# A graph attention layer with residual and norm: one product moved by a slot in the planned order, and the last chunk's residual and norm moved to VectorE

## The chip, the core and the metric

The kernel runs on one core of a Trainium2 chip, in one launch. The metric is the device time of an execution in microseconds (us), lower is better; it is compared as a median over several runs.

The engines are named as in the profile: PE is TensorE (PE for matmuls, PEld for weight loads), DVE is VectorE, ACT is ScalarE, POOL is GpSimd, SP is SyncE, which here only issues DMAs. A name with a q behind it is the engine's queue.

## What is computed

Eight graphs of 1500 nodes with 64 features each. Each has its own 0/1 adjacency matrix `a` of 1500 by 1500, drawn with a density of 0.0053. One layer of masked attention with 4 heads of 16 features, then bias, relu, the residual and a layer norm without learned factors:

```python
feats   = einsum('bnf,hfo->bhno', x, kernel)
f_self  = einsum('bnf,hfd->hbnd', x, attention_kernel)
f_other = einsum('bnf,hfd->hbdn', x, attention_kernel_2)
scores  = einsum('hbnd,hbdm->hbnm', f_self, f_other)
masked  = a * scores
masked  = where(masked >= 0, masked, 0.2 * masked) / sqrt(16)
masked  = masked + where(a == 0, -1e9, 0)
attn    = softmax(masked, axis=-1) * where(a == 0, 0, 1)
out     = relu(einsum('bhnm,bhmo->bhno', attn, feats) + bias)
return layernorm(x + out, eps=1e-5)      # over the 64 features
```

All inputs and the output are float32.

## The kernel before

**Tiling.** A graph has 12 tiles of 128 nodes (the last has 92). Four tiles of queries make a chunk, so there are 3 chunks in a graph and 24 chunks in all; the third chunk of a graph is 476 wide in place of 512. For each chunk the program goes over 24 steps `u`: key tile `u // 2`, and in it two heads in each step. PE makes the transposed raw scores of a step (two matmuls at L935, with the mask added by two more at L933, except in the steps of `POOL_STEPS`, in which POOL adds the mask afterwards at L432). ACT runs a leaky relu out of PSUM (Prelu, L590), and once for each key tile, so every two steps, an Exp of both steps in place (L547). PE then multiplies the probabilities with the values (`attend`, L863), three key tiles behind (`LAG`).

`scores` in PSUM is double buffered by steps: PE may make the scores of step `u` once the Prelu of step `u - 2` has read its half. `exps` holds 8 steps.

**The tops.** The softmax needs an upper bound of each row. For the next chunk, PE makes the raw scores of a query tile and a head in the other orientation (`raw_scores`, L838) into the PSUM tensor `turn`, and DVE takes masked maxima of them. `turn` has two parts, each with one buffer: the wide part of 1024 columns (`top_wide`: two matmuls, read by DVE at L623), and the narrow part of 476 columns (`top_narrow`: one matmul, read at L632). A chunk has 16 pairs of these. A product in the wide part waits for the last read of the wide part (`wide_read`), one in the narrow part for the last read of the narrow part (`narrow_read`).

**Other users of `turn`.** The factors of the next graph are made in the first chunk of each graph from the second on, in two halves: `q_k` (four passes over `x_t` at L798, in the wide part), which DVE copies to `part1` as bf16 (L688) and subtracts from the product to give `rest` (L691, two instructions). POOL then splits `rest` further (`split`), once both halves are there. `x_t`, `values`, `finish` (the four transposes of the attended chunk, L832, in the narrow part) and `shifts` also use it.

**What sets the order.** Each engine has its own list in program order, and waits on semaphores. The order of the products in `turn` and of their reads by DVE comes from one table, `uses`, that a small planner fills: a chunk has 36 slots, three to a key tile. In PE's program slot `3*mt` lies behind the first step of key tile `mt`, slot `3*mt + 1` behind its second step and ahead of `attend`, and slot `3*mt + 2` behind `attend`. `Q_K_AT` (L162) gives the slots of the two halves of `q_k`. `own_uses` collects these; `top_slots` then lays the tops into the slots around them: it counts off DVE's assumed cost of what is fixed (`VE_WORK`), and puts no wide top into the slots of a fixed product and the one behind (`held`, L190). `uses` is read by PE (`produce_in_slots`) and by DVE (L754 to L776), so both see the same order.

**The end of a chunk.** For chunk `k - 1`, DVE empties `attended` (L672), PE transposes it (L832), DVE divides by the sums (`finish`, L701 to L705), POOL adds the bias, takes the relu and adds the residual (`add_residual`, L474, L478, L482), DVE takes mean and variance (`statistics`, L714, L718), POOL makes `rstd` by a power of -0.5 and scales the four tiles (`norm`, L487, L489, L494), and SP stores them. For all chunks but the last this lies beside the steps of the next chunk. For the last chunk it stands alone behind everything.

Of the kernel before, what the change touches and what calls it, by code (L numbers as in the profile page):

```python
# [5 lines left out]
def graph_attention_resnorm(nc: bass.Bass, x: bass.AP, adj: bass.AP, w_value: bass.AP, w_self: bass.AP,  # L6
                            w_other: bass.AP, bias: bass.AP, out: bass.AP):
    F32, BF16 = mybir.dt.float32, mybir.dt.bfloat16
    ALU, ACT = mybir.AluOpType, mybir.ActivationFunctionType

    GRAPHS, N, F = x.shape
    HEADS, _, D = w_value.shape
    TILE = 128
    TILES = -(-N // TILE)
    CT = 4
    CHUNK = CT * TILE
    CPG = TILES // CT
    CHUNKS = GRAPHS * CPG
# [8 lines left out]
    SLOPE, SCALE, EPS = 0.2, D ** -0.5, 1e-5  # L27
# [10 lines left out]
    with ctx:  # L38
        def sb(name, shape, dt=F32):
            return ctx.enter_context(nc.sbuf_tensor(name, shape, dt))  # L40

        def sem(name):
            return ctx.enter_context(nc.semaphore(name))
# [5 lines left out]
        bias_row = sb("bias_row", [TILE, F])  # L49
        own_head = sb("own_head", [128, HEADS], BF16)  # L50
        minus_half = sb("minus_half", [TILE, CT])
# [3 lines left out]
        residual = sb("residual", [TILE, CT, F])  # L55
# [27 lines left out]
        hidden = sb("hidden", [TILE, CT, F])  # L83
        stats = sb("stats", [TILE, CT, 6])
        moments = sb("moments", [TILE, CT, 2])
        var_eps = sb("var_eps", [TILE, CT])
        rstd = sb("rstd", [TILE, CT])
        normed = sb("normed", [TILE, CT, F])
# [14 lines left out]
        residual_landed = sem("residual_landed")  # L103
        stacks_landed = [sem(f"stacks_landed{h}") for h in range(HEADS)]
        shifts_landed = sem("shifts_landed")
        out_landed = sem("out_landed")
# [13 lines left out]
        narrow_read = sem("narrow_read")  # L120
# [20 lines left out]
        stats_ready = sem("stats_ready")  # L141
        rstd_step = sem("rstd_step")
        normed_ready = sem("normed_ready")

        PAIRS = TILES // 4
        wide = turn[:, 0:2, :]
# [3 lines left out]
        def in_pairs(of, a):  # L150
            return of[:, a * PADDED // 2:(a + 1) * PADDED // 2].rearrange("p (q b n) -> p b q n", q=PAIRS, b=2)

        def first_q_k(a):

            return (wide if a == 0 else scores[:, 0])[:, :, 0:PAIRS * TILE].rearrange("p b (q n) -> p b q n", n=TILE)
# [3 lines left out]

        X_T_AT, Q_K_AT, VALUES_AT, FINISH_AT, SHIFTS_AT, SUMS_AT = 15, (3, 13), 15, 10, 28, 8  # L162
        STATISTICS_AT = 29

        HOLD = 2
# [55 lines left out]
        use_no = {}  # L221
# [13 lines left out]
        def width(k):  # L235

            return CHUNK if k % CPG < CPG - 1 else N - (CPG - 1) * CHUNK
# [10 lines left out]
        def chunk_loads(k):  # L248

            return k + 1 + (k + 1) // CPG  # L250
# [29 lines left out]
        def _(sp):  # L280
# [32 lines left out]
                                 ).then_inc(residual_landed, 16)  # L313

            def store_chunk(k):
                sp.wait_ge(normed_ready, k + 1)
                n0, whole = k % CPG * CHUNK, width(k) // TILE
                sp.dma_start(out[k // CPG, n0:n0 + whole * TILE, :].rearrange("(t p) f -> p t f", p=TILE),
                             normed[:, 0:whole, :]).then_inc(out_landed, 16)
                if whole < CT:  # L320
                    sp.dma_start(out[k // CPG, n0 + whole * TILE:N, :], normed[0:LAST, whole, :]
                                 ).then_inc(out_landed, 16)
# [29 lines left out]
            for k in range(CHUNKS):  # L352
# [22 lines left out]
                if k > 0:  # L375
                    store_chunk(k - 1)
# [10 lines left out]
        def _(gp):  # L387
# [21 lines left out]
            def copy_own_head(p):  # L409
                gp.tensor_scalar(k_stack[PARTS:ROWS, p], own_head[PARTS:ROWS, :].rearrange(  # L410
                    "r (h a) -> r h a", a=1).to_broadcast([3 * HEADS, HEADS, N]), 0.0, 1.0, ALU.add, ALU.mult
                                 ).then_inc(consts_gp, 1)
                gp.wait_ge(consts_gp, 11 + p)
# [22 lines left out]
            def split(g):  # L436
                if g == 1:
                    gp.wait_ge(part1_ready, 4)
                    gp.tensor_tensor(rest[:, :], rest[:, :], part1[:, :], ALU.subtract).then_inc(first_rest, 1)
                    gp.wait_ge(first_rest, 3)  # L440
                else:
                    gp.wait_ge(wide_read, use_no["q_k", (g, 1)])
                gp.tensor_scalar(part2[:, :], rest[:, :], 0.0, 1.0, ALU.add, ALU.mult).then_inc(part2_ready, 1)
                gp.wait_ge(part2_ready, g + 2)
                gp.tensor_tensor(part3[:, :], rest[:, :], part2[:, :], ALU.subtract).then_inc(part3_ready, 1)
# [24 lines left out]
            def add_residual(k):  # L470
                if k == 0:
                    gp.wait_ge(bias_in, 16)
                gp.wait_ge(narrow_read, use_no["finish", k])
                gp.tensor_tensor(hidden[:, :, :], hidden[:, :, :],  # L474
                                 bias_row[:, :].rearrange("p (a f) -> p a f", a=1).to_broadcast([TILE, CT, F]),
                                 ALU.add).then_inc(hidden_step, 1)
                gp.wait_ge(hidden_step, 2 * k + 1)
                gp.tensor_scalar(hidden[:, :, :], hidden[:, :, :], 0.0, 1.0, ALU.max,  # L478
                                 ALU.mult).then_inc(hidden_step, 1)
                gp.wait_ge(hidden_step, 2 * k + 2)  # L480
                gp.wait_ge(residual_landed, 16 * chunk_loads(k))
                gp.tensor_tensor(hidden[:, :, :], hidden[:, :, :], residual[:, :, :],  # L482
                                 ALU.add).then_inc(hidden_ready, 1)

            def norm(k):
                gp.wait_ge(stats_ready, k + 1)
                gp.tensor_scalar(var_eps[:, :], moments[:, :, 1], EPS, 1.0, ALU.add, ALU.mult).then_inc(rstd_step, 1)  # L487
                gp.wait_ge(rstd_step, 2 * k + 1)
                gp.tensor_tensor(rstd[:, :], var_eps[:, :], minus_half[:, :], ALU.pow).then_inc(rstd_step, 1)  # L489
                gp.wait_ge(rstd_step, 2 * k + 2)  # L490
                if k > 0:
                    gp.wait_ge(out_landed, 16 * chunk_loads(k - 1))
                for t in range(CT):
                    last = gp.tensor_scalar(normed[:, t, :], hidden[:, t, :], moments[:, t, 0:1], rstd[:, t:t + 1],  # L494
                                            ALU.subtract, ALU.mult)
                last.then_inc(normed_ready, 1)

            copy_own_head(0)
            gp.wait_ge(padded, 3)

# [10 lines left out]
            for k in range(CHUNKS):  # L511
                gp.wait_ge(mask_turned[k % 2], 16 * CT * (k // 2 + 1))
                for u in range(STEPS):
# [9 lines left out]
                        make_shift(k + 1)  # L523
                    if u == SPLIT_AT and k % CPG == 0 and 2 <= k // CPG + 1 < GRAPHS:
                        split(k // CPG + 1)
            add_residual(CHUNKS - 1)
            norm(CHUNKS - 1)

        @block.scalar
        def _(act):  # L530
# [67 lines left out]
        def _(ve):  # L598
# [96 lines left out]
            def finish(k):  # L695
                ve.wait_ge(narrow_full, use_no["finish", k])
                if k > 0:

                    ve.wait_ge(normed_ready, k)
                both = narrow.rearrange("p (t h d) -> p t h d", t=CT, h=HEADS)  # L700
                ve.tensor_scalar(floor_z[:, :, :], both[:, :, :, D], 1e-30, None, ALU.max).then_inc(norm_z, 1)  # L701
                ve.wait_ge(norm_z, 2 * k + 1)
                ve.reciprocal(recip_z[:, :, :], floor_z[:, :, :]).then_inc(norm_z, 1)
                ve.wait_ge(norm_z, 2 * k + 2)
                ve.tensor_tensor(hidden[:, :, :].rearrange("p t (h d) -> p (t h) d", h=HEADS),  # L705
                                 narrow.rearrange("p (t d) -> p t d", d=32)[:, :, 0:D],
                                 recip_z[:, :, :].rearrange("p t (h a) -> p (t h) a", a=1).to_broadcast(
                                     [TILE, CT * HEADS, D]),
                                 ALU.mult).then_inc(narrow_read, 1)

            def statistics(k):
                ve.wait_ge(hidden_ready, k + 1)
                for t in range(CT):
                    last = ve.bn_stats(stats[:, t, :], hidden[:, t, :])  # L714
                last.then_inc(stats_step, 1)
                ve.wait_ge(stats_step, k + 1)
                for t in range(CT):
                    last = ve.bn_aggr(moments[:, t, :], stats[:, t, :])  # L718
                last.then_inc(stats_ready, 1)

            def leaky(k, u):
                g, m = STEPS * k + u, slice(0, rows_of(u // 2))
                ve.wait_ge(scores_full, g + 1)
                if g >= EXPS:
# [3 lines left out]
                ve.scalar_tensor_tensor(exps[m, g % EXPS, :, 0:width(k)], raw, SLOPE, raw,  # L728
                                        ALU.mult, ALU.max).then_inc(leaky_by_ve, 1)

            for a in range(2):
                ve.wait_ge(part1_ready, a + 1)
                for odd in range(2):
                    last = ve.tensor_tensor(in_pairs(rest, a)[:, odd], first_q_k(a)[:, odd],
                                            in_pairs(part1, a)[:, odd], ALU.subtract)
                last.then_inc(first_rest, 1)
# [39 lines left out]
                        statistics(k - 1)  # L776
            empty_attended(CHUNKS - 1)
            finish(CHUNKS - 1)
            statistics(CHUNKS - 1)

        @block.tensor
        def _(pe):
# [188 lines left out]
```

## Time and profile before

| | us |
|---|---|
| median of 3 runs | 1142.08 |
| lowest and highest | 1140.55, 1142.76 |
| the profiled execution, its own time | 1140.28 |
| span of the profiled execution | 1138.4 |
| PE busy | 1032.0 (91%) |
| ACT busy | 1043.4 (92%) |
| DVE busy | 835.1 (73%) |
| POOL busy | 879.9 (77%) |

The span is the time from the first to the last recorded event of one core; the execution's own time is 1.9 us more. Busy shares are those of instructions. Matmuls are pipelined, so their starts say more than their lengths: two matmuls of 512 columns that follow each other start 0.22 us apart, though each is shown with 0.38 us.

### The profile page before, as it was taken

To read this page: it belongs to the slowest core of one execution; us is meant where nothing else is said; L and a number is where in the kernel's file an instruction comes from. 1 tells how busy PE (TensorE), PEld (TensorE's weight loads), DVE (VectorE), ACT (ScalarE), POOL (GpSimd) and SP (SyncE) were. 2 spreads that over 40 slices of the span, in tenths; PEclk is the share of its full clock that TensorE was granted. 3 is DMA by queue.
4 is the path that set the end of the run, shared out by engine and by line. 5 is a ranking of instruction groups with operands and counts; after the bars stand their busy time and mean duration, and the time that the engine had idled before them with its cause. 6 is when DMAs were issued, how large, how long until landed. Compare 5 with 4: busy or idle time off the path is not lost.

```text
span 1138.4 us, 17136 instructions
## 1 busy us (share of the span) xinstructions
PE 1032.0 (91%) x5696; PEld 348.3 (31%) x5760; DVE 835.1 (73%) x1915; ACT 1043.4 (92%) x874; POOL 879.9 (77%) x729
## 2 busy tenths in 40 slices
PE   5688999999999999999999999999999999999874
PEld 3132333333333333333333333323333333333211
DVE  3877778787787787787787877877877877777400
ACT  2088999999999999999999999999999999999994
POOL 6565786977978877978869779788778797686674
PEclk9599999999999999999999999999999999999997
DMA  7792851737634554627516376345556275233000
GB/s 187 201 281 43 202 145 33 185 68 192 161 75 133 103 168 138 173 56 185 152 52 183 68 195 161 57 150 104 160 143 173 56 175 136 66 61 67 7 10 9
DMA packets 216743, 139.81 MB, mean 123 GB/s; under 512 B 197360, under 2 KB 198512, under 8 KB 216656
## 3 DMA queue, kind: packets, MB, share of 16 engines
q1 hardware_dynamic: 214112, 137.44, 48.2%
q10 hardware_dynamic: 2544, 1.29, 0.5%
q8 instruction: 45, 0.74, 0.3%
q14 instruction: 42, 0.34, 0.1%
HBM read 78.28 MB, written 3.07 MB: 71 GB/s over the span
## 4 chain that ended last, share of the span: by engine, by line
PE 38%; issue 19%; ACT 17%; DVE 13%; POOL 11%; ACTq 1%; DMA 1%; DVEq 0%; POOLq 0%
ACT exps L590 13%; PE turn L838 12%; PE scores L935 10%; PE attended L863 10%; DVE masked_out L623 7%; POOL exps L432 6%; PE scores L933 5%; ACT exps L547 3%; DVE masked_out L610 2%; POOL normed L494 2%; POOL mask L425 2%; DVE masked_out L632 2%; DVE shift_rows L668 1%; PE turn L798 1%; POOL rstd L489 1%
## 5 line engine op out<-in xcount | busy, mean ns | idle before, releaser
L432 POOL TENSOR_TENSOR exps<-exps,mask_t 128x1024 f32<-128x1024 f32 (+3 forms) x248 | 518.5, 2093 | 197.4 <-ACT exps L590 190.5
L590 ACT ACTIVATE exps<-scores 128x1024 f32<-128x1024 f32 (+3 forms) x576 | 553.8, 1015 | 45.4 <-PE scores L935 43.7
L547 ACT ACTIVATE exps<-exps 128x2048 f32<-128x2048 f32 (+3 forms) x288 | 543.4, 1887 | 6.2 <-POOL exps L432 1.9
L623 DVE CUSTOM_DVE_ANT_0 masked_out<-turn,mask 128x1024 bf16<-128x1024 f32 (+1 forms) x368 | 449.9, 1223 | 121.0 <-PE turn L838 109.7
L935 PE MATMUL scores<-q_stack,k_stack 108*128 108x512 bf16 (+3 forms) x1152 | 392.4, 376 | 20.2 <-ACT exps L590 11.7
L838 PE MATMUL turn<-k_stack,q_stack 96*128 96x512 bf16 (+1 forms) x1128 | 362.0, 383 | 40.3 <-DVE halves L623 17.7
L863 PE MATMUL attended<-exps,values 128*32 128x512 f32 (+3 forms) x2304 | 303.6, 597 | 2.2 <-ACT exps L547 2.2
L632 DVE CUSTOM_DVE_ANT_0 masked_out<-turn,mask 128x476 bf16<-128x476 f32 (+1 forms) x368 | 239.3, 650 | 51.2 <-PE turn L838 46.4
L933 PE MATMUL scores<-mask_t,eye_b 128*128 128x512 bf16 (+3 forms) x592 | 222.0, 375 | 7.0 <-ACT exps L590 7.0
L838 PEld LDWEIGHTS turn<-k_stack,q_stack 96*128 96x128 bf16 (+1 forms) x1128 | 95.9, 100 | 320.2 <-DVE halves L623 116.9
L935 PEld LDWEIGHTS scores<-q_stack,k_stack 108*128 108x128 bf16 (+1 forms) x1152 | 108.1, 100 | 178.7 <-ACT exps L590 66.5
L425 POOL TENSOR_SCALAR mask<-adj_in 128x1500 bf16<-128x1500 f32 x96 | 138.6, 1443 | 20.3 <-DMA adj_in<-in_adj_dram 8.3
L933 PEld LDWEIGHTS scores<-mask_t,eye_b 128*128 128x128 bf16 (+1 forms) x656 | 65.4, 100 | 101.6 <-ACT exps L590 33.6
L863 PEld LDWEIGHTS attended<-exps,values 128*32 128x32 f32 (+1 forms) x2304 | 46.6, 108 | 114.2 <-issue 80.7
L494 POOL TENSOR_SCALAR normed<-hidden,moments,rstd 128x64 f32<-128x64 f32 x96 | 54.6, 583 | 2.7
L672 DVE COPY sums<-attended 128x512 f32<-128x512 f32 (+1 forms) x24 | 16.2, 675 | 34.8 <-PE attended L863 34.1
L632 DVE DVE_READ_ACCUMULATOR2_ANT halves<- 128x1 f32 (+1 forms) x368 | 30.4, 83 | 0.0
L623 DVE DVE_READ_ACCUMULATOR2_ANT halves<- 128x1 f32 (+1 forms) x368 | 30.3, 82 | 0.0
L714 DVE BATCH_NORM_STATS2 stats<-hidden 128x6 f32<-128x64 f32 x96 | 14.4, 213 | 18.1 <-POOL hidden L482 17.9
L478 POOL TENSOR_SCALAR hidden<-hidden 128x256 f32<-128x256 f32 x24 | 25.8, 1077 | 2.1
L668 DVE CAST shift_rows<-turn 12x512 bf16<-12x512 f32 x24 | 16.7, 697 | 13.6 <-PE turn L827 13.5
L489 POOL TENSOR_TENSOR rstd<-var_eps,minus_half 128x4 f32<-128x4 f32 x24 | 25.0, 1041 | 2.0
(83 smaller groups left out, 369.2 us busy)
## 6 DMA issues: line engine op xcount, KB each, us to landing
adj_in<-in_adj_dram SPq DMA_DIRECT2D x88, 750.0 KB, 5.8
q_stack<-part SPq DMA_DIRECT2D x192, 46.9 KB, 2.1
k_stack<-part SPq DMA_DIRECT2D x168, 46.9 KB, 2.1
adj_in<-in_adj_dram SPq DMA_DIRECT2D x8, 468.8 KB
x_in<-in_x_dram SPq DMA_DIRECT2D x8, 352.0 KB
residual<-in_x_dram SPq DMA_DIRECT2D x16, 128.0 KB
out_dram<-normed SPq DMA_DIRECT2D x16, 128.0 KB
mask_t<-mask SPq DMA_TRANSPOSE x96, 4.2
```

Source lines behind the costliest of these rows:

```text
L425: gp.tensor_scalar(mask[0:rows, k % 2, t, 0:N], adj_in[0:rows, n % ADJS, :], -1.0, MASKED, ALU.add, ALU.mult).then_inc(mask_ready, 1)
L432: gp.tensor_tensor(exps[m, g % EXPS, :, 0:n], exps[m, g % EXPS, :, 0:n], mask_t[m, k % 2, mt, 0:n].rearrange("m (a n) -> m a n", a=1).to_b ...
L489: gp.tensor_tensor(rstd[:, :], var_eps[:, :], minus_half[:, :], ALU.pow).then_inc(rstd_step, 1)
L494: last = gp.tensor_scalar(normed[:, t, :], hidden[:, t, :], moments[:, t, 0:1], rstd[:, t:t + 1], ALU.subtract, ALU.mult)
L547: act.activation(both, both, ACT.Exp, scale=SCALE).then_inc(probs_ready, 1)
L590: act.activation(exps[m, g % EXPS, :, 0:width(k)], scores[m, g % 2, :, 0:width(k)], ACT.Prelu, alpha=SLOPE).then_inc(leaky_by_act, 1)
L623: ve.tensor_tensor_reduce(out=masked_out[n, 0, 0:2 * CHUNK], in0=wide[n, :, :].rearrange("n b m -> n (b m)"), in1=mask[n, k % 2, t, 0:2 * ...
L632: ve.tensor_tensor_reduce(out=masked_out[n, 1, 2 * CHUNK:N], in0=narrow[n, 0:N - 2 * CHUNK], in1=mask[n, k % 2, t, 2 * CHUNK:N], scale=1.0 ...
L838: return pe.matmul(into[0:rows, 0:width(a)], q_stack[0:PARTS, par(k), h, n0:n0 + rows], k_stack[0:PARTS, par(k), h, m0:m0 + width(a)], sta ...
L863: last = pe.matmul(attended[32 * h:32 * h + 32, 0:width(k)], values[m, par(k), mt, h, :], exps[m, g % EXPS, h % 2, 0:width(k)], start=mt = ...
L933: pe.matmul(into, eye_b[0:rows, 0:rows], mask_t[0:rows, k % 2, mt, 0:n], start=True, stop=False, skip_group_check=True)
L935: last = pe.matmul(into, k_stack[:, p, h, m0:m0 + rows], q_stack[:, p, h, n0:n0 + n], start=u in POOL_STEPS[c], stop=True, skip_group_chec ...
```

## The change

Two edits, in one version.

1. `Q_K_AT` goes from `(3, 13)` to `(4, 13)`: the first half of the next graph's factors moves from slot 3, between the two steps of key tile 1, to slot 4, behind both of them. This happens in chunks 3, 6, 9, 12, 15 and 18, six times in all. The planner then puts one narrow top (the eighth of chunk `k + 1`) into slot 3, which stood in slot 6. All other slots stay as they are.
2. For the last chunk alone, DVE adds the bias, does relu and residual in one instruction (`scalar_tensor_tensor`, max with 0 and then add), and scales the four tiles into `normed`. POOL still makes `var_eps` and `rstd`. The store of the last chunk waits for the semaphore `last_normed`.

```diff
-        X_T_AT, Q_K_AT, VALUES_AT, FINISH_AT, SHIFTS_AT, SUMS_AT = 15, (3, 13), 15, 10, 28, 8
+        X_T_AT, Q_K_AT, VALUES_AT, FINISH_AT, SHIFTS_AT, SUMS_AT = 15, (4, 13), 15, 10, 28, 8
...
             def store_chunk(k):
-                sp.wait_ge(normed_ready, k + 1)
+                if k < CHUNKS - 1:
+                    sp.wait_ge(normed_ready, k + 1)
+                else:
+                    sp.wait_ge(last_normed, 1)
...
+            def last_rstd(k):
+                gp.wait_ge(last_step, 4)
+                gp.tensor_scalar(var_eps[:, :], moments[:, :, 1], EPS, 1.0, ALU.add, ALU.mult).then_inc(rstd_step, 1)
+                gp.wait_ge(rstd_step, 2 * k + 1)
+                gp.tensor_tensor(rstd[:, :], var_eps[:, :], minus_half[:, :], ALU.pow).then_inc(rstd_step, 1)
...
-            add_residual(CHUNKS - 1)
-            norm(CHUNKS - 1)
+            last_rstd(CHUNKS - 1)
...
+            def last_norm(k):
+                ve.wait_ge(narrow_read, use_no["finish", k])
+                ve.tensor_tensor(hidden[:, :, :], hidden[:, :, :],
+                                 bias_row[:, :].rearrange("p (a f) -> p a f", a=1).to_broadcast([TILE, CT, F]),
+                                 ALU.add).then_inc(last_step, 1)
+                ve.wait_ge(last_step, 1)
+                ve.wait_ge(residual_landed, 16 * chunk_loads(k))
+                ve.scalar_tensor_tensor(hidden[:, :, :], hidden[:, :, :], 0.0, residual[:, :, :], ALU.max, ALU.add
+                                        ).then_inc(last_step, 1)
+                ve.wait_ge(last_step, 2)
+                for t in range(CT):
+                    last = ve.bn_stats(stats[:, t, :], hidden[:, t, :])
+                last.then_inc(last_step, 1)
+                ve.wait_ge(last_step, 3)
+                for t in range(CT):
+                    last = ve.bn_aggr(moments[:, t, :], stats[:, t, :])
+                last.then_inc(last_step, 1)
+                ve.wait_ge(last_step, 4)
+                ve.wait_ge(rstd_step, 2 * k + 2)
+                ve.wait_ge(out_landed, 16 * chunk_loads(k - 1))
+                for t in range(CT):
+                    last = ve.tensor_scalar(normed[:, t, :], hidden[:, t, :], moments[:, t, 0:1], rstd[:, t:t + 1],
+                                            ALU.subtract, ALU.mult)
+                last.then_inc(last_normed, 1)
...
             empty_attended(CHUNKS - 1)
             finish(CHUNKS - 1)
-            statistics(CHUNKS - 1)
+            last_norm(CHUNKS - 1)
```

How the first edit moves instructions: PE, from the wide top that stands ahead of the first factors of graph 2, in chunk 3. Before:

```order
L838 MATMUL turn<-k_stack,q_stack 128x512 x2
L935 MATMUL scores<-q_stack,k_stack 128x512 x2
L798 MATMUL turn<-x_t,w_scores 128x384 x2
L933 MATMUL scores<-mask_t,eye_b 128x512
L935 MATMUL scores<-q_stack,k_stack 128x512
L933 MATMUL scores<-mask_t,eye_b 128x512
L935 MATMUL scores<-q_stack,k_stack 128x512
L863 MATMUL attended<-exps,values 32x476 x4
L935 MATMUL scores<-q_stack,k_stack 128x512 x2
L838 MATMUL turn<-k_stack,q_stack 128x476
```

The same place of the changed kernel (its lines are 35 further on PE):

```order
L873 MATMUL turn<-k_stack,q_stack 128x512 x2
L970 MATMUL scores<-q_stack,k_stack 128x512 x2
L873 MATMUL turn<-k_stack,q_stack 128x476
L968 MATMUL scores<-mask_t,eye_b 128x512
L970 MATMUL scores<-q_stack,k_stack 128x512
L968 MATMUL scores<-mask_t,eye_b 128x512
L970 MATMUL scores<-q_stack,k_stack 128x512
L833 MATMUL turn<-x_t,w_scores 128x384 x2
L898 MATMUL attended<-exps,values 32x476 x4
L970 MATMUL scores<-q_stack,k_stack 128x512 x2
```

The two products of the factors now stand behind the four matmuls of step 3, and the narrow top, which stood behind step 4, stands in their old place. The first scores row is step 2, the next four rows with the mask are step 3, the last scores row is step 4.

DVE at the same place, from the narrow top ahead of the last wide one. Before:

```order
L632 ISA masked_out,halves<-turn,mask 128x476
L632 ISA halves 128x1
L623 ISA masked_out,halves<-turn,mask 128x1024
L623 ISA halves 128x1
L688 CAST part<-turn 128x2x3x128
L691 TENSOR_TENSOR rest<-turn,part 128x3x128 x2
L632 ISA masked_out,halves<-turn,mask 128x476
L632 ISA halves 128x1
L623 ISA masked_out,halves<-turn,mask 128x1024
```

And of the changed kernel:

```order
L642 ISA masked_out,halves<-turn,mask 128x476
L642 ISA halves 128x1
L633 ISA masked_out,halves<-turn,mask 128x1024
L633 ISA halves 128x1
L642 ISA masked_out,halves<-turn,mask 128x476
L642 ISA halves 128x1
L698 CAST part<-turn 128x2x3x128
L701 TENSOR_TENSOR rest<-turn,part 128x3x128 x2
L633 ISA masked_out,halves<-turn,mask 128x1024
```

DVE reads the narrow top ahead of the factors, and the next wide top right behind them.

## Rows read from the trace of the kernel before

**Rows 1.** The page, part 4: the chain that ended last, by engine

```profile
PE 38%; issue 19%; ACT 17%; DVE 13%; POOL 11%; ACTq 1%; DMA 1%; DVEq 0%; POOLq 0%
```

**Rows 2.** Windows view, one graph: busy us (instructions) of the engines, PEclk, DMA

```profile
201.20:334.30 133.10, 126.14 (x716) 43.19 (x728) 104.95 (x243) 129.70 (x108) 108.47 (x91) 1.00 0.54 131
```

**Rows 3.** Timeline of ACT, in chunks 3 and 18: start, us, what, idle before

```profile
198.46 1.02 ACT L590 ACTIVATE exps<-scores 128x1024 f32<-128x1024 f32 x1
201.20 1.03 ACT L590 ACTIVATE exps<-scores 128x1024 f32<-128x1024 f32 x1 [1.73 <-PE scores L935]
...
227.63 1.90 ACT L547 ACTIVATE exps<-exps 128x2048 f32<-128x2048 f32 x1
229.65 1.94 ACT L590 ACTIVATE exps<-scores 128x1024 f32<-128x1024 f32 x2
...
233.55 1.02 ACT L590 ACTIVATE exps<-scores 128x1024 f32<-128x1024 f32 x1 [0.16 <-PE scores L935]
...
867.05 1.02 ACT L590 ACTIVATE exps<-scores 128x1024 f32<-128x1024 f32 x1 [1.73 <-PE scores L935]
```

**Rows 4.** Timeline of PE in chunk 3, steps 2 to 8

```profile
197.79 0.60 PE L935 MATMUL scores<-q_stack,k_stack 108*128 108x512 bf16 x2
199.28 0.92 PE L798 MATMUL turn<-x_t,w_scores 64*128 64x384 f32 x4 [0.89 <-DVE halves L623]
200.12 0.39 PE L933 MATMUL scores<-mask_t,eye_b 128*128 128x512 bf16 x1
...
201.10 1.01 PE L863 MATMUL attended<-exps,values 128*32 128x476 f32 x8
202.03 0.60 PE L935 MATMUL scores<-q_stack,k_stack 108*128 108x512 bf16 x2
202.48 0.37 PE L838 MATMUL turn<-k_stack,q_stack 96*128 96x476 bf16 x1
202.68 0.38 PE L933 MATMUL scores<-mask_t,eye_b 128*128 128x512 bf16 x1
...
203.56 0.60 PE L838 MATMUL turn<-k_stack,q_stack 96*128 96x512 bf16 x2
...
207.50 1.07 PE L863 MATMUL attended<-exps,values 128*32 128x512 f32 x8
208.62 0.61 PE L935 MATMUL scores<-q_stack,k_stack 108*128 108x512 bf16 x2
```

**Rows 5.** Timeline of DVE at the same place

```profile
197.99 1.23 DVE L623 CUSTOM_DVE_ANT_0 masked_out<-turn,mask 128x1024 bf16<-128x1024 f32 x1
199.14 0.08 DVE L623 DVE_READ_ACCUMULATOR2_ANT halves<- 128x1 f32 x1
200.24 0.96 DVE L688 CAST part<-turn 128x768 bf16<-128x768 f32 x1 [1.02 <-PE turn L798]
201.23 1.02 DVE L691 TENSOR_TENSOR rest<-turn,part 128x384 f32<-128x384 f32 x2
202.88 0.65 DVE L632 CUSTOM_DVE_ANT_0 masked_out<-turn,mask 128x476 bf16<-128x476 f32 x1 [0.63 <-PE turn L838]
```

**Rows 6.** Timeline of POOL in chunk 3, its mask add of step 14

```profile
224.53 2.13 POOL L432 TENSOR_TENSOR exps<-exps,mask_t 128x1024 f32<-128x1024 f32 x1
226.97 0.20 POOL L455 TENSOR_SCALAR clipped<-top 128x16 f32<-128x16 f32 x1 [0.30 <-DVE top L643]
```

**Rows 7.** Timeline of all engines, the end of the last chunk

```profile
1127.86 0.42 DVE L705 TENSOR_TENSOR hidden<-turn,recip_z 128x256 f32<-128x256 f32 x1
1128.37 0.72 POOL L474 TENSOR_TENSOR hidden<-hidden,bias_row 128x256 f32<-128x256 f32 x1 [2.75 <-DVE hidden L705]
...
1131.10 0.60 DVE L714 BATCH_NORM_STATS2 stats<-hidden 128x6 f32<-128x64 f32 x4 [2.82 <-POOL hidden L482]
...
1132.49 1.03 POOL L489 TENSOR_TENSOR rstd<-var_eps,minus_half 128x4 f32<-128x4 f32 x1
1133.63 2.27 POOL L494 TENSOR_SCALAR normed<-hidden,moments,rstd 128x64 f32<-128x64 f32 x4
```

More of the change, by code:

```diff
@@ L143, in graph_attention_resnorm @@
         normed_ready = sem("normed_ready")
+        last_step = sem("last_step")
+        last_normed = sem("last_normed")
         PAIRS = TILES // 4
```

## Prediction, written before the changed kernel was run

> **What bounds the kernel now.** I read the chain that ended last first. No engine holds it alone: PE has 38%, ACT 17%, DVE 13%, POOL 11% [rows 1]. So I went on to the windows, one graph long. In 133.10 us ACT is busy for 129.70 and PE for 126.14; DVE (104.95) and POOL (108.47) have room on average [rows 2]. Two engines are nearly full at once, and what one of them gains counts only as far as the other follows. The granted clock of PE is 1.00 there, the 2.4 GHz level.
>
> ACT's own idle time is then the place to look. It misses only 3.4 us in a graph, and half of it is one gap: 1.73 us ahead of the Prelu of step 3, waiting for PE's scores. It stands at 201.20 and again at 867.05, with the same 1.73 [rows 3]; there are six, one for each `q_k` half at slot 3.
>
> The timeline of PE says where it comes from. Step 2 starts at 197.79, the factors only at 199.28, and 0.89 us of that is idle, released by a DVE read at L623 [rows 4]. DVE reads the wide top from 197.99, and its accumulator until 199.22 [rows 5]. The factors need the same wide buffer, and PE's list is in order, so step 3 stands behind them: it starts at 200.12, and ACT can start 1.08 behind that, at 201.20. That is the wait which ends last in this stretch.
>
> **Part 1, the factors one slot later.** PE's new order is step 2, narrow top, step 3, factors, `attend`, step 4, step 5, wide top. I price each piece by the distance between starts in rows 4: two matmuls of step 2 or 4 take 0.45 (202.03 to 202.48), a narrow top 0.20 (202.48 to 202.68), the factors 0.84 (199.28 to 200.12), step 3 0.98 (200.12 to 201.10), `attend` 0.93 (201.10 to 202.03), step 5 0.88 (202.68 to 203.56).
> - Step 2 is through at 197.79 + 0.45 = 198.24. The narrow top needs DVE's read of the narrow part before it, which is done, since DVE already works on the wide one from 197.99. So step 3 starts at 198.44 and ACT can take it 1.08 later, at 199.52, just behind its Prelu of step 2 (198.46 + 1.02 = 199.48). ACT's gap shrinks from 1.73 to about 0.05.
> - The factors start at 199.42, after the wide read (199.22): no wait. The pieces then put the wide top behind step 5 at 198.24 + 0.20 + 0.98 + 0.84 + 0.93 + 0.45 + 0.88 = 202.52, where it was 203.56. **PE is 1.04 us earlier.**
> - DVE has to follow. It reads the narrow top in 0.65 + 0.08 from 199.24 on, inside what was a 1.02 us idle. The factors are done at 199.42 + 0.92 = 200.34; the cast takes 0.96 and the two subtractions 1.02 [rows 5], so it ends at about 202.40. The wide top at 202.52 finds its buffer free, by a margin of only 0.1.
> - Further down PE waits for ACT once: an `attend` shown with 1.01 is followed 0.93 later (201.10 to 202.03), so the one of 207.50, shown with 1.07, lets go at 208.49, but step 8 starts at 208.62 [rows 4]. It needs the Prelu of step 6. ACT, earlier by more than PE, gives this 0.12 back too. PE then stands at 1.16 us earlier.
>
> The moved narrow top costs nothing: PE makes it where it was idle, and DVE reads it where it was idle. No DMA is moved, and POOL's split waits for the second half at slot 13, not for this one.
>
> **What is late next.** ACT first gains 1.68. But at steps 20 and 21 it already waits for PE (0.16 at 233.55 [rows 3]), so from there it has PE's gain and no more. POOL is the other limit: it works without a break until the mask add of step 14 ends at 224.53 + 2.13 = 226.66, with 0.30 of idle only behind it [rows 6], and nothing in that stretch releases it earlier. The Exp of key tile 7 needs this add and ran at 227.63 [rows 3]; it can be earlier by 227.63 - 226.76 = 0.87, with 0.10 for the handover. The next Prelu, at 229.65, stood 0.12 behind the end of that Exp [rows 3], which gives back as much: 0.99. So the ends for one graph are 0.87 and 1.16; I take **1.1**, times six **6.6 us**. Behind that point all engines wait for each other and move together; I see no fixed time, such as a DMA, that the gain would run into.
>
> At this place a rule speaks for more. The Trainium skill's "Perfetto Trace Analysis" (Identifying the Most-Contended Engine) says to find the gaps on the engine with the highest occupancy and to remove what blocks it. By it the gap of ACT, 1.68 us, would be the gain. The trace has PE 3.6 us behind ACT in busy time of a graph, so I count PE's gain, and keep the other as a rival.
>
> **Part 2, the last chunk.** All of it stands alone behind the kernel, so each us counts. From the end of `hidden` at 1128.28 to the first statistics at 1131.10 are 2.82 us: three POOL instructions with their handovers, of which the first takes 0.72 [rows 7]. Two on DVE take their place. The row nearest to them is DVE's own tensor_tensor of the same 128x256 shape, 0.42; for `scalar_tensor_tensor` there is no row, and I take the same. With three handovers of 0.04 that is 0.96, a saving of 1.86. Statistics, `var_eps` and `rstd` stay as they are. The four scalings take 2.27 on POOL. On DVE the nearest row is the four statistics of 128x64, 0.60 in all [rows 7]; `rstd` ends at 1133.52, and its handover is about the same. Saving 1.67. **Together 3.5 us.** Bounds: if each of the six instructions costs 0.07 to 0.13 more, 3.0; if the scalings take 0.45 and the others 0.35 each, 3.8.
>
> For the scalings, the Trainium skill's "VectorE: DVE Perf Modes" (The perf-mode tier table) states that a float32 tensor_scalar from SBUF handles two elements in a cycle. By it the four would come out about 0.13 us shorter, an estimate from the page's 0.96 GHz; no row here shows such an instruction at this size.
>
> **Sum.** The profiled execution took 1140.28 us (span 1138.4). 1140.28 - 6.6 - 3.5 = 1130.2. It stands 1.8 below the median of 1142.08; against the median the forecast is 1142.08 - 10.1 = **1132.0 us**. A difference under 0.2%, 2.3 us, could not be told from none.
>
> **The rivals.**
> - **ACT's whole gap is gained.** If PE also makes up its waits for DVE later in the chunk, ACT keeps its 1.68: 10.1 + 3.5 = 13.6, or 1128.5 us. For it: ACT is the fuller engine. Against: rows 3 show it waiting for PE 32 us later, and rows 6 show POOL with no slack of that size. 12%.
> - **Most of the first part is absorbed.** The margin of 0.1 at the wide top and the 0.87 at POOL are both tight; the three engines may meet again at some other point and give back all but 0.3 for each graph. Then 1.8 + 3.5 = 5.3, or 1136.8 us; with nothing left, 1138.6. 18%.
> - **Slower: the next wide top waits for DVE's late read of the factors.** They are read one slot later, and the wide top of slot 7 still stands ahead of `attend` and step 6 on PE. If the read ends after PE comes there, PE stands and ACT starves behind it. It decides from 203.56 on, where the wide top started before; the read would have to end over 1.1 us later than my 202.40. To make the kernel slower it must also eat the 3.5 of the end: a read that ends at 205.1 loses 1.5 us for each graph, 9.0 - 3.5 = 5.5, or 1147.6 us. Against: DVE's idle of 1.02 takes the narrow top whole. 4%.
> - **Nothing that can be measured**: both parts smaller than their bounds, or the planner's order meeting a wait I do not see, 1141 us. 4%. That the edit does not do what it says is excluded by the order of instructions shown above.
>
> **The numbers.** The forecast (1129.5 to 1134.5) has 62%. The range goes from 1128.3, which takes in most of the ACT rival, to 1137.0, which takes in the better half of the absorbed case; the rest of that, the slower one and the unmeasurable one are left out. All cases but the last two are faster by over 0.2%: 0.91 with a little taken off for a tail that is smaller than priced; same 0.05, slower 0.04.
>
> **What would show it.** In the profile after: ACT's gap of 1.73 ahead of step 3's Prelu gone, or under 0.15; no idle of PE ahead of L833; the six graphs 132.0 us long in place of 133.1; ACT's waits for PE around steps 20 and 21 grown by about 0.5 together, which is where its extra lead is lost; the Exp of key tile 7 released by POOL. PE idle ahead of the wide top behind step 5, released by DVE's `rest`, would speak for the slower rival, and periods of 131.4 for the faster one. At the end, from the end of `hidden` to the end of the last `normed` 7.6 us before, about 4.1 now. I am wrong if the periods shrink by less than 0.8 or more than 1.3, or the end by less than 3.0.

## The result, and the profile after

The changed kernel took 1134.26 us, the median of 6 runs (1133.1 to 1136.73), against 1142.15 for the kernel before in 6 runs. The ratio is 0.9934, with a 95% interval from 0.9917 to 0.9951, so 5.6 to 9.5 us are gained. In a second comparison, in a later session, it was 0.9941 (0.9926 to 0.9955). The ratios and their intervals are taken over all runs of both kernels, so they need not equal the ratio of the two medians.

The profiled execution is the slowest of the six: 1136.73 us, with a span of 1134.8. Its granted clock was 0.50 (all at the 1.2 GHz level) from 56 to 66 us and 0.90 from 66 to 104 us, where the profile before had 0.75 and 1.00 (all at 2.4 GHz). When step 2 of chunk 3 starts, ahead of the first moved instruction, it is 4.5 us behind, so the two spans can't be subtracted. I compare stretches instead. First the windows view over five graphs of the kernel before, from the cast of the first factors in chunk 3 to the one in chunk 18:

```profile
200.24:866.09 665.85, 630.72 (x3561) 215.92 (x3600) 525.16 (x1216) 648.53 (x540) 542.34 (x450) 1.00 0.53 131
```

The same stretch of the changed kernel (columns as in [rows 2]):

```profile
204.86:867.30 662.44, 629.49 (x3564) 216.09 (x3605) 529.22 (x1215) 651.12 (x541) 542.34 (x451) 1.00 0.53 132
```

665.85 - 662.44 = 3.41 us in five graphs, **0.68 us for each**, at a granted clock of 1.00 on both sides; for six that is 4.1. (Of the five, the one from chunk 6 to chunk 9 is about 0.3 longer than the others, before and after. Where a single length of a graph is given, it is that of the others: 133.11 before, 132.43 after.) DVE is busy for 4.1 us more in these five, though it was given no more work there. That is the trail to follow.

Timeline of PE at the place of [rows 4], changed kernel:

```profile
202.29 0.60 PE L970 MATMUL scores<-q_stack,k_stack 108*128 108x512 bf16 x2
...
203.90 0.92 PE L833 MATMUL turn<-x_t,w_scores 64*128 64x384 f32 x4
...
207.00 0.59 PE L873 MATMUL turn<-k_stack,q_stack 96*128 96x512 bf16 x2
...
232.41 0.61 PE L873 MATMUL turn<-k_stack,q_stack 96*128 96x512 bf16 x2 [0.68 <-DVE halves L633]
```

Step 2 starts 4.50 us later than in the profile before, which is the lost start. Against that shift the factors have no idle ahead of them any more, and the wide top behind step 5 starts 4.71 us behind step 2, in place of 5.77. But the last row has an idle of 0.68 ahead of another wide top, 25 us on, which was 0.16 before:

```profile
228.57 0.61 PE L838 MATMUL turn<-k_stack,q_stack 96*128 96x512 bf16 x2 [0.16 <-DVE halves L623]
```

Timeline of ACT, changed kernel:

```profile
202.96 2.06 ACT L600 ACTIVATE exps<-scores 128x1024 f32<-128x1024 f32 x2
...
231.30 1.91 ACT L557 ACTIVATE exps<-exps 128x2048 f32<-128x2048 f32 x1 [0.23 <-POOL exps L437]
233.49 1.94 ACT L600 ACTIVATE exps<-scores 128x1024 f32<-128x1024 f32 x2 [0.29 <-PE scores L970]
...
237.39 1.02 ACT L600 ACTIVATE exps<-scores 128x1024 f32<-128x1024 f32 x1 [0.16 <-PE scores L970]
```

The Prelus of key tile 1, steps 2 and 3, now stand in one row of 2.06: the gap of 1.73 is gone. (So it is at the five other places.) Two new waits stand at 231.30 and 233.49, and the wait at step 20 is 0.16 as before [rows 3].

Between them stands the cause. DVE, then POOL, changed kernel:

```profile
230.03 1.19 DVE L653 TENSOR_TENSOR top<-halves 128x16 f32<-128x16 f32 x1
231.14 1.21 DVE L633 CUSTOM_DVE_ANT_0 masked_out<-turn,mask 128x1024 bf16<-128x1024 f32 x1
...
229.05 2.13 POOL L437 TENSOR_TENSOR exps<-exps,mask_t 128x1024 f32<-128x1024 f32 x1
```

`top` is the maximum of the two halves, 16 numbers in each partition. It took 0.18 us at this place before:

```profile
226.70 0.18 DVE L643 TENSOR_TENSOR top<-halves 128x16 f32<-128x16 f32 x1
```

Now it takes 1.19, and ends at 231.22, just behind POOL's mask add (229.05 + 2.13 = 231.18). The next wide read comes behind it, and PE's next wide top (232.41) waits for that read. From the start of this `top` to that of the `top` in the next chunk are 44.51 us, in place of 44.01 before (230.03 to 274.54, and 226.70 to 270.71): 0.50 are lost here. All 23 of them, by the view of one line, before and after (duration in ns: least, median, most):

```profile
L643 DVE TENSOR_TENSOR top<-halves x23: 175/955/1293, 94.4 to 1066.3; 128x16 f32<-128x16 f32 x23
```

```profile
L653 DVE TENSOR_TENSOR top<-halves x23: 176/1046/1272, 96.3 to 1066.7; 128x16 f32<-128x16 f32 x23
```

Before, 7 of the 23 took 0.18 us, the one for chunk 1 and the six in the chunks with moved factors; after, one. Each of the others ends 0.02 to 0.05 us behind the end of a mask add of POOL, whatever it took, 0.35 to 1.29 us.

The end of the last chunk, all engines, changed kernel:

```profile
1127.43 0.42 DVE L715 TENSOR_TENSOR hidden<-turn,recip_z 128x256 f32<-128x256 f32 x1
1127.89 0.42 DVE L743 TENSOR_TENSOR hidden<-hidden,bias_row 128x256 f32<-128x256 f32 x1
1128.35 0.42 DVE L748 SCALAR_TENSOR_TENSOR hidden<-hidden,residual 128x256 f32<-128x256 f32 x1
1128.80 0.60 DVE L752 BATCH_NORM_STATS2 stats<-hidden 128x6 f32<-128x64 f32 x4
...
1130.19 1.02 POOL L507 TENSOR_TENSOR rstd<-var_eps,minus_half 128x4 f32<-128x4 f32 x1
1131.30 0.99 DVE L762 TENSOR_SCALAR normed<-hidden,moments,rstd 128x64 f32<-128x64 f32 x4 [1.48 <-issue]
```

From the end of `hidden` (1127.85) to the first statistics are 0.95 us in place of 2.82 [rows 7]. From the end of `rstd` (1131.21) to the end of `normed` (1132.29) are 1.08 in place of 2.38. Together with the unchanged middle the stretch takes 4.44 in place of 7.62: **3.2 us**.

So the traces account for 4.1 + 3.2 = 7.3 us of the measured 7.9; the rest lies within the interval.

### The profile page after: what moved, and what is told of

It is laid out like the page before. It is cut to its first block and busy times, and to the rows that moved or that the text cites. A ratio compares the mean times of both kernels' runs of the same rounds, so it can differ in the third digit from the quotient of the medians.

```text
span 1134.8 us, 17135 instructions
## 1 busy us (share of the span) xinstructions
PE 1034.2 (91%) x5696; PEld 349.6 (31%) x5760; DVE 842.0 (74%) x1921; ACT 1046.6 (92%) x874; POOL 875.0 (77%) x722
## 3 DMA queue, kind: packets, MB, share of 16 engines
q10 hardware_dynamic: 2544, 1.29, 0.6%
## 5 line engine op out<-in xcount | busy, mean ns | idle before, releaser
L499 POOL TENSOR_SCALAR normed<-hidden,moments,rstd 128x64 f32<-128x64 f32 x92 | 52.3, 584 | 2.6
L653 DVE TENSOR_TENSOR top<-halves 128x16 f32<-128x16 f32 x23 | 23.6, 1028 | 3.0
```

## The experiments

Theory P, formed on these rows: `top` has two SBUF operands and is held by POOL's mask add, which also has two; the slot edit moved DVE earlier and POOL not, so that `top` now meets the add. Theory E: the Exp of key tile 7 waits for the same add, and that alone sets the pace. In all of them the length of a graph is the distance between the casts of the first factors of two graphs, as above. Profiles of kernels with the same code in that stretch, from different sessions, differ in it by up to 0.1 us (132.33 and 132.43, 133.04 and 133.11).

### Each edit alone

```diff
-        X_T_AT, Q_K_AT, VALUES_AT, FINISH_AT, SHIFTS_AT, SUMS_AT = 15, (3, 13), 15, 10, 28, 8
+        X_T_AT, Q_K_AT, VALUES_AT, FINISH_AT, SHIFTS_AT, SUMS_AT = 15, (4, 13), 15, 10, 28, 8
```

> The slot edit alone, tail as before. In the changed kernel a graph takes 132.43 us against 133.11 before, six times, so 4.0 us of the 7.9 should be this edit: about 1138.1 us, ratio 0.9965. If the two edits helped each other, or the rest of the 7.9 that the tail does not explain (0.7 us) belonged to the slot, it would be 1137.4 or less. My blind theory of 1.1 us for each graph would have given 1135.5.

Measured: 1135.83 us against 1141.3 for the kernel before in the same session, ratio 0.9966 (0.9952 to 0.9979). The ratio gives 3.9 us, with an interval from 2.4 to 5.5; the medians alone are 5.5 apart. A graph takes 132.33 us.

The other edit alone is the changed kernel with `Q_K_AT` put back to `(3, 13)`.

> The end of the last chunk alone, slot 3 as before. The two traces give 7.62 against 4.44 us from the end of hidden to the end of normed, 3.2 us: about 1139.0 us, ratio 0.9972, graphs 133.1 us long. The rival, that the two profiles differ in the end by clock and the edit is worth as much as blind (3.5) or more, gives 1138.6 or less.

Measured: 1138.8 us, ratio 0.9981 (0.9972 to 0.999), or 2.2 us with an interval from 1.1 to 3.2. A graph takes 133.04 us. The trace has 4.43 us from the end of `hidden` to the end of `normed`, again 3.2 less than before. The runs put it lower than the trace does, with 3.2 at the edge of their interval. The two ratios multiplied give 0.9947, against 0.9934 and 0.9941 for both edits: within the intervals the two edits add up.

### `top` with one SBUF operand

```diff
-                ve.tensor_tensor(top[:, k % 2], halves[:, k % 2, 0], halves[:, k % 2, 1], ALU.max).then_inc(top_ready, 1)
+                ve.tensor_reduce(top[:, k % 2], halves[:, k % 2].rearrange("n s t h -> n t h s"),
+                                 mybir.AxisListType.X, ALU.max).then_inc(top_ready, 1)
```

On the changed kernel:

> The changed kernel, with the maximum of the two halves (top, 128x16 on DVE) as a tensor_reduce over one SBUF tensor in place of a tensor_tensor over two. Theory P (port): the two-input form is held until POOL's running mask add ends (0.18 us when POOL is free, 1.19 in the changed kernel), which makes the next wide top late and takes 0.4 to 0.5 of the 1.1 us a graph. Then the reduce takes about 0.2 us at every one of the 23 places, PE's idle of 0.68 ahead of the wide top behind it shrinks to about 0.2, and a graph takes 132.0 us or a little less: 1131.5 to 1132. Theory E (the Exp of key tile 7 waits for POOL's add of step 14, 0.23 us, and that alone sets the pace): top gets short but a graph stays at 132.4, 1134 us. Theory T (top is long for another reason, such as its operands or its place): it stays long.

Measured: 1127.08 us, ratio 0.9879 (0.9866 to 0.9893). The groups of DVE have, for all 23 (busy us, mean ns, idle before):

```profile
L653 DVE TENSOR_REDUCE top<-halves 128x16 f32<-128x32 f32 x23 | 4.3, 188 | 3.0
```

and PE's idle ahead of the wide top in question is back at its old size, while the Exp of key tile 7 still waits for POOL:

```profile
228.54 0.61 PE L874 MATMUL turn<-k_stack,q_stack 96*128 96x512 bf16 x2 [0.16 <-DVE halves L633]
...
227.97 1.91 ACT L557 ACTIVATE exps<-exps 128x2048 f32<-128x2048 f32 x1 [0.27 <-POOL exps L437]
```

A graph takes 131.25 us. Theory P named each sign, and was too low in the size: it expected 132.0 or a little less. Theory E falls: the Exp waits for 0.27 us, more than the 0.23 of the changed kernel, and the graphs are 1.2 us shorter all the same. The edit changes two things of `top` at once, the kind of instruction and the number of its SBUF tensors, so this run alone doesn't say which of them frees it.

The same on the kernel before:

> The kernel before, with the same tensor_reduce. Before, top took 0.18 us in the first chunk of each graph, where the mask add had just ended, and about 1 us in the others. Theory P: short everywhere. In the first chunk nothing changes; if the hold in the other chunks is covered by DVE's idle time (ACT sets the pace there), the time stays at 1142.1 within 0.5; if it is on the path there too, it falls by up to 0.8 for each of 16 places, 1130 to 1141.

Measured: 1137.97 us, ratio 0.9975 (0.9965 to 0.9985), a graph in 132.43 us, 0.68 less than before. So the hold was on the path before the change too, in chunks other than the first of a graph; I had left that open. It is also the part of the last run that theory P had not counted: of its 1.18 us off the changed kernel 0.68 come from the other chunks, and 0.50 from the first. This settles the size of the slot edit: with `top` short on both sides, two runs of one session, it takes a graph from 132.43 to 131.25, **1.18 us**. The prediction's sum had 1.16 ahead of the step that cut it down to what POOL allows. (That the changed kernel with the long `top` and the kernel before with the short one both take 132.43 is chance.) The whole times of the two runs say the same: 1137.97 - 1127.08 = 10.9 us for both edits of the change with `top` short, where six times 1.18 and 3.2 are 10.3.

### POOL's residual behind its add of step 14

The hold can be taken away from POOL's side too, with `top` as it was. On the changed kernel:

```diff
-                    if u == RESIDUAL_AT and k > 0:
+                    if u == (15 if k % CPG == 0 else RESIDUAL_AT) and k > 0:
                         add_residual(k - 1)
```

> The changed kernel, with POOL's three residual instructions behind its mask add of step 14 in place of ahead of it, in the first chunk of each graph. Nothing else moves on DVE. Theory P: top is held as long as the POOL instruction that runs when it comes. Now that is the end of the relu or the last add (0.7 to 1.1 us each) in place of the mask add, so top takes 0.3 to 0.9 us in these 7 chunks and ends earlier; a graph takes 131.9 to 132.3 us, and the wait of the Exp of key tile 7 for POOL goes. Time 1131.5 to 1133.8. If a long top had nothing to do with POOL's place, it would keep 1.19 us there and a graph 132.4.

Measured: 1130.36 us, ratio 0.9922 (0.99 to 0.9944), a graph in 131.92 us; both at or below the low end of what was expected. The interval of the ratio overlaps that of the changed kernel, as one of the four runs took 1136.17 us, so the reading rests on the trace. DVE, and POOL beside it, in chunk 3:

```profile
225.07 0.18 DVE L653 TENSOR_TENSOR top<-halves 128x16 f32<-128x16 f32 x1
...
224.36 1.08 POOL L483 TENSOR_SCALAR hidden<-hidden 128x256 f32<-128x256 f32 x1
```

The sign is that of theory P. A graph is 0.51 us shorter than in the changed kernel, which is the 0.50 that the other cure gave in the first chunk, and the way to the next chunk's `top` is back at 44.00 us. Against the 133.11 before it is 1.19 shorter, the size of the slot edit again; the kernel before with POOL's residual moved was not run, so this takes it that the move by itself gives nothing there. The wait of the Exp went as expected. But the expectation was wrong on one point: `top` ran in 0.18 us in the middle of POOL's relu, which reads one SBUF tensor, in all six chunks with moved factors. So it isn't any POOL instruction that holds it. Every long `top` here runs into a mask add, which reads two; no `top` here began within another POOL instruction with two SBUF tensors, such as the bias or the residual, so those are not tried.

### The scalings of the last chunk as two instructions

```diff
+                ve.wait_ge(out_landed, 16 * chunk_loads(k - 1))
+                def over(v):
+                    return v.to_broadcast([TILE, CT, F])
+
+                ve.tensor_tensor(hidden[:, :, :], hidden[:, :, :], over(moments[:, :, 0:1]), ALU.subtract
+                                 ).then_inc(last_step, 1)
+                ve.wait_ge(last_step, 5)
                 ve.wait_ge(rstd_step, 2 * k + 2)
-                ve.wait_ge(out_landed, 16 * chunk_loads(k - 1))
-                for t in range(CT):
-                    last = ve.tensor_scalar(normed[:, t, :], hidden[:, t, :], moments[:, t, 0:1], rstd[:, t:t + 1],
-                                            ALU.subtract, ALU.mult)
-                last.then_inc(last_normed, 1)
+                ve.tensor_tensor(normed[:, :, :], hidden[:, :, :], over(rstd[:, :].rearrange("p (t a) -> p t a", a=1)),
+                                 ALU.mult).then_inc(last_normed, 1)
```

> The changed kernel, with the four scalings of the last chunk (0.99 us) as two tensor_tensor of 128x256 with broadcasts: hidden minus mean while POOL makes rstd, then times rstd. If the subtraction is done beside POOL's two instructions (0.42 us, hidden), the end comes rstd + 0.07 + 0.42, 0.57 us earlier than now. If theory P holds for it too, and POOL has begun when it comes, it is held until POOL's var_eps or rstd ends, and the gain is 0.1 us or none. In both cases the time is within 0.6 us of the changed kernel's 1134; the trace decides.

Measured: 1132.94 us, ratio 0.9937 (0.9925 to 0.995), not to be told from the changed kernel. The timeline tells more:

```profile
1126.51 0.42 DVE L763 TENSOR_TENSOR hidden<-hidden,moments 128x256 f32<-128x256 f32 x1
1126.57 0.43 POOL L505 TENSOR_SCALAR var_eps<-moments 128x4 f32<-128x4 f32 x1 [5.18 <-DVE moments L756]
1127.08 1.02 POOL L507 TENSOR_TENSOR rstd<-var_eps,minus_half 128x4 f32<-128x4 f32 x1
1128.20 0.43 DVE L767 TENSOR_TENSOR normed<-hidden,rstd 128x256 f32<-128x256 f32 x1 [1.26 <-POOL rstd L507]
```

The subtraction came 0.06 us ahead of POOL and ran free, but now POOL's `var_eps` took 0.43 in place of 0.20 and ended 0.07 behind it. So from the end of the moments to the end of `normed` the gain is 2.47 - 2.15 = 0.32 us, in place of 0.57, and it is POOL that was slowed here, not DVE. The three later runs with this end show the same 0.43.

### Both, and further

The changed kernel with `tensor_reduce` for `top` and this end:

> The changed kernel with both: tensor_reduce for top, and the end of the run before. e3_top_reduce gave 1127.1; with 0 to 0.6 off: 1126.5 to 1127.1, graphs of 131.27 us.

Measured: 1127.43 us, ratio 0.9884 (0.987 to 0.9897), a graph in 131.31 us; as without the new end, within the intervals. PE's wait ahead of the second half of the factors is still there:

```profile
209.35 0.92 PE L838 MATMUL turn<-x_t,w_scores 64*128 64x384 f32 x4 [0.59 <-DVE halves L633]
```

That kernel with `Q_K_AT = (4, 14)`:

> As the run before, and the second half of the factors one slot later too (4, 14), behind attend. PE's idle ahead of it was 0.59 us; the planner now puts another narrow and wide top ahead of it, into slot 13. If PE's idle goes, as with the first half, a graph takes 130.7: 1123.5. If the wide top at slot 13 takes the place of the factors and waits for the same DVE read, the idle only moves: 1127 as before or worse.

Measured: 1128.66 us, ratio 0.9902 (0.9884 to 0.9919), a graph in 131.55 us, 0.24 longer. The times can't tell the two kernels apart (this one's runs go from 1126.13 to 1131.68); the traces can. The idle of 0.59 was split and grew to 0.73, not filled:

```profile
209.62 0.61 PE L878 MATMUL turn<-k_stack,q_stack 96*128 96x512 bf16 x2 [0.40 <-DVE halves L633]
211.56 0.92 PE L838 MATMUL turn<-x_t,w_scores 64*128 64x384 f32 x4 [0.33 <-DVE halves L633]
```

The wide top that the planner put into slot 13 waits for DVE, and the factors behind it wait again. The first half had a narrow top to go ahead of it, which uses another buffer; here a user of the same buffer came in between.

The kernel of e8_both with POOL's residual moved as well, and the changed kernel once more in the same session:

> e8_both with POOL's residual behind its add of step 14 too. The two cures of the held top act on the same 1.16 us in the first chunk of a graph, so together they give no more than one: theory P says 131.3 us a graph and 1127, as e8_both. Only the wait of the Exp of key tile 7 for POOL (0.3 us) goes as well; if that wait cost something by itself, a graph takes up to 0.3 less, 1125.5.

> The changed kernel once more, on the chip of the run before, for a comparison with it: ratio to the kernel before 0.9934 as measured first, or 0.9938 by the traces (4.0 + 3.2 us off 1142). e10_all should be 6 to 7 us faster than this.

Measured: 1128.84 us for the first, ratio 0.9886 (0.9871 to 0.9901), a graph in 131.30 us; 1134.95 us for the second, ratio 0.9941 (0.9926 to 0.9955); 6.1 us lie between them, as expected. The two cures don't add up, as expected too. The Exp's wait for POOL is gone in the first and a graph is no shorter, which speaks once more against theory E. The fastest kernels are those with `tensor_reduce` for `top` on top of the change; their intervals overlap, and the simplest of them took 1127.1 us.

## Why the prediction was right or wrong

Forecast 1132.0, range 1128.3 to 1137.0, measured 1134.26: right in sign and within the range, with 7.9 us gained where 10.1 were forecast. But the larger of its two terms failed by the prediction's own sign: it called itself wrong if a graph shrank by less than 0.8 us, and a graph shrank by 0.68. For six graphs that is 4.1 in place of 6.6; the end was 0.3 too high as well. Both misses go the same way, so nothing cancelled: the total is within the range because the range was wide. By its steps:

- **ACT's gap of 1.73 comes from PE's wait ahead of the factors.** Right. Gap and wait both went, in all six places.
- **PE's new order, piece by piece.** Right, to 0.02 us: the wide top behind step 5 was put 4.73 us behind the start of step 2 and came 4.71 behind it. The narrow top was free, and the margin of 0.1 at DVE held, so the slower rival had no place here.
- **1.16 us at the end of it.** Right as a potential: 1.18 and 1.19 us for each graph were measured once `top` was free, by either cure.
- **What is late next.** Here the prediction failed. It saw that POOL has no break until 226.66 and isn't moved by the edit [rows 6], and drew from it that the Exp of key tile 7 would wait. The Exp did (0.83 us earlier, 0.87 forecast). It missed what else that add does: it holds DVE's `top`. That instruction had started 0.04 us behind the add's end before, so any gain of DVE ran straight into it. It left 0.68 us for each graph, 0.50 less than the 1.18. Forecast was 1.1, although the prediction's own working gave 0.87 or, with the handover behind the Exp, 0.99 as what POOL allows; why 1.1 was taken over these it doesn't say. The trace of before had the sign of it: of 23 equal instructions of 16 elements 16 were slow, with a median of 0.955 us for all and 0.175 for the fastest.
- **ACT's waits at steps 20 and 21 would grow by 0.5.** Wrong, for the same reason: the lead was lost earlier, at key tile 7 and step 18 (0.23 and 0.29).
- **The end, 3.5 us.** The mechanism was right, the sum 0.3 too high. Bias and residual on DVE came out as priced (0.42 each, 1.87 saved, 1.86 forecast). The four scalings are the term that was mis-sized: 0.99 us, not the 0.60 of the four statistics, so 1.30 saved, not 1.67. By the Trainium skill's "VectorE: DVE Perf Modes" (The perf-mode tier table), two elements in a cycle, they were estimated at 0.13 less, 0.47. The measurement decides: at 64 elements, with two scalars for each partition from SBUF, they took 0.25 each. Whether two elements went through in a cycle isn't shown by this.
- **The rivals.** "ACT's whole gap" (1128.5) didn't come: even with `top` free a graph gave 1.2, not 1.68. The rule of the Trainium skill's "Perfetto Trace Analysis" (Identifying the Most-Contended Engine, and Optimization Strategy behind it) points to the right gap here, but the gain was PE's 1.2 of it. "Most is absorbed" named the right kind of event, three engines meeting again, and not the place; it asked for 0.3 a graph left, and 0.68 was.

## What to carry to other kernels

When an edit moves two engines against a third that stays, list everything the third does in that stretch, and for each ask both who waits for its result and who can't run beside it. The second doesn't show as a wait in this profile: it shows as a long duration of a short instruction, so compare the least, the median and the most of each group before pricing. Of the two products that waited for their buffer here, the one put behind a user of another buffer lost its wait; the one put behind a user of the same buffer kept it, in two parts.

## What the runs showed of the hardware

- A VectorE `tensor_tensor` of 128x16 with both operands in SBUF took 0.18 us alone, and up to 1.29 us when a GpSimd `tensor_tensor` of 128x1024 was running; it then ended 0.02 to 0.05 us behind that one. As a `tensor_reduce` over one SBUF tensor of 128x32 it took 0.19 us at all 23 places. The Trainium skill's "SBUF — State Buffer" (SBUF: two separate sides) says that VectorE and GpSimd share a port pair by an exclusive lock, and that a VectorE instruction with two SBUF inputs takes it against a GpSimd instruction that reads SBUF. The mask adds agree with that. GpSimd's relu doesn't: it reads one SBUF tensor, and did not hold `top` (0.18 us within its 1.08, six times, in the run with POOL's residual moved). There the measurement decides; why it is so is open.
- The hold goes the other way too: GpSimd's `var_eps` of 128x4 took 0.43 us in place of 0.20 when a VectorE `tensor_tensor` of 128x256 with both operands in SBUF had begun 0.06 us ahead of it, in all four runs that have this pair.
- The granted clock from 56 to 104 us differed between executions of kernels with the same code there (0.50 and then 0.90 in one, 0.75 and then 1.00 in another), and the profile with the lower clock was 4.5 us behind at step 2 of chunk 3. Behind that stretch the lengths of a graph compared to within 0.1 us.
